# Eight key tiles in eight PSUM banks while the inputs arrive, and a changed transfer order (cross-attention and routed feed-forward, 8 cores)

## Chip, cores and metric

The kernel runs on 8 cores of one Trainium2 chip, each core on one batch element, with no exchange between cores. The metric is the device time in microseconds of the slowest core. Engines: TensorE (PE), VectorE (DVE), ScalarE (ACT), GpSimd (POOL), SyncE (SP, which issues transfers).

## The reference, cut to what matters

For each batch element: x is 224 x 512, ctx 750 x 512, 16 heads of 32.

```
n      = layernorm(x)
q,k,v  = n @ wq.T + bq,  ctx @ wk.T + bk,  ctx @ wv.T + bv      # 512 -> 512 each
scores = (q / sqrt(32)) @ k.T + attn_bias;  masked keys -> lowest float
x      = x + softmax(scores) @ v @ wo.T + bo                    # per head, 224 x 750
y      = layernorm(x)
w      = two nearest of 32 prototypes of y, softmax over their distances
out    = x + sum over both: w * (A[i] @ (B[i] @ y) + bias[i])   # rank 16
```

All of it is float32. The kernel gets that accuracy from three matmuls for each product: operands are split into a high part (rounded to the format that PE multiplies) and a low part (what the rounding left), and high x high, high x low and low x high are accumulated (`PASSES`, L40).

## The kernel before, in words

Each engine has its own instruction list, written out by hand in one function, and the lists meet by semaphores only (`wait_ge` before an instruction, `then_inc` on it). An engine works its list in order, so an instruction that waits holds up all behind it.

*Stage of the inputs.* The context, transposed, comes as four tiles of 128 rows x 750 (`ctx_raw`), and so do the rows of the key weights (`w_raw[KEY]`). The transfers of SP stand in one queue (L281 to L300): mask, first two key weights, x, the other two key weights, the second half of the last context tile (L286), half of the query weights (L287), then bias, value weights, the last column block of the key weights (L294), the rest of the query weights (L296), and constants. ACT issues the other context tiles (L508 to L513), POOL the bias columns (L322). ACT makes the high parts as tiles arrive: weight k, then context k (L514 to L520); then the high part of the first half of the query weights (`high_wq(0)`, L525); then it scales x by its layernorm factors (L534), which needs `shift_ready` from DVE; then come the high parts of the key tiles (`high_key`, L455), of the transposed x (`high_x`, L448), of the value weights (`high_wv`, L529) and of the queries (`high_query`, L461). DVE makes the low parts (`low_ctx` L866, `low_wk` L861), x's mean and variance (`variance`, L647 and L649, then L877 and L878), and the refinement of the inverse root (`refine_root`, L706 to L711) from POOL's first estimate (L394); after these the low parts of keys, x and queries (L662, L654, L668). POOL makes the low parts of the query and value weights (`low_wq`, L399; `low_wv`, L404).

A key tile j is one of four column groups g (four heads, 128 rows of the result) times one of two halves f of the 750 keys (376 and 374). PE holds six of the eight tiles in PSUM banks at once (`K_TILES = 6`: `side_ps`, `out_ps` and the four `score_ps`) and adds the three passes of each context tile as it comes (`first_keys`, `last_keys`, `key_pass` L1040). The fourth column group is not touched here: its weights are not among those loaded first (`KC` = 384 of 512 columns). The other two banks, `prob_ps`, hold PE's warm-up matmuls (`keep_warm`, L985) and then the transposed x.

Then follow two query groups (`query`, L968), the spreading of the mask over rows, the first scores (`quarter_scores`, L1108), and the first value matmuls (L1060).

*Units.* A unit w is one head times one half of the 224 rows, 32 in all. For a unit PE transposes the exponentials (`turn`, L1123, two halves into `prob_ps`), and between the turns of consecutive units it does the scores ahead, value matmuls (units 0 to 11), weighing by values (`weigh`, L1140; `WEIGH_UNITS`), and projections (`project_out`, L1165; `O_UNITS`). The two late key tiles run here: `LATE_KEYS` deals their 24 matmuls (L1033) out over units 12, 13, 14, 16 and 17, into `side_ps`, and their high and low parts are made in units 15 and 17 (`HIGH_KEY_UNITS`).

*POOL behind it.* POOL splits the output weights (`split_out`), then the two feed-forward weights (`split_fb`, `split_fa`, L332 and L334), which share one staging buffer, so each load (L303, L311, L313) waits for the split before it. `split_fb` writes over the key weights and therefore waits for all eight key tiles:

```
eng.wait_ge(key_acc_ready, 2 * NG)      # L376
eng.wait_ge(fb_loaded, 16)
```

After `split_fa` it makes the bias rows (L432, L434, `fb_ready`). DVE's `residual(0)` in unit 29 (L751) waits for these, and the copies of the next units stand behind it in DVE's list.

*End.* Layernorm of the new x, distances, feed-forward down and up, output.

Of the kernel before, what the change touches and what calls it, by code (L numbers as in the profile page):

```python
# [10 lines left out]
ALU = mybir.AluOpType  # L11
# [71 lines left out]
def build(nc, x, ctx_t, bias, mask, w_in_t, b_in, w_out_t, b_out, protos_t, fb_t, fa_t, f_bias, temp, out):  # L83
    with ExitStack() as ctx:
# [123 lines left out]
        key_bank = ring + score_bank + [side_ps, side_ps]  # L208
# [16 lines left out]
        wk_last_loaded = sem("wk_last_loaded")  # L225
        wk_last_hi_ready, wk_last_ready = sem("wk_last_hi_ready"), sem("wk_last_ready")
# [53 lines left out]
        def _(eng):  # L280
            eng.dma_start(mask_u8[:, :], mask.partition_broadcast(1)).then_inc(mask_loaded, 16)  # L281
            for k in range(KT):
                if k == 2:
                    eng.dma_start(x_in[:, :, :], x.rearrange("(c t) e -> t c e", c=TC)).then_inc(x_loaded, 16)
                eng.dma_start(w_raw[KEY][:, k, 0:KC], w_in_t[k * P:(k + 1) * P, E:E + KC]).then_inc(wk_loaded[k], 16)
            eng.dma_start(ctx_raw[:, KT - 1, SH[0]:S], ctx_t[(KT - 1) * P:KT * P, SH[0]:S]).then_inc(ctx_loaded[KT], 16)  # L286
            eng.dma_start(w_raw[QUERY][:, :, 0:2 * P], w_in_t[:, 0:2 * P].rearrange("(k p) e -> p k e", p=P))\  # L287
               .then_inc(wq_loaded[0], 16)
            for c in range(TC):
# [4 lines left out]
            eng.dma_start(w_raw[KEY][:, :, KC:E], w_in_t[:, E + KC:2 * E].rearrange("(k p) e -> p k e", p=P))\  # L294
               .then_inc(wk_last_loaded, 16)
# [25 lines left out]
        def _(eng):  # L321
            eng.dma_start(bias_col[:, :], b_in).then_inc(bias_col_loaded, 16)  # L322
# [89 lines left out]
            eng.tensor_tensor(w_lo[KEY][:, :, KC:E], w_raw[KEY][:, :, KC:E], w_hi[KEY][:, :, KC:E].bitcast(F32),  # L412
                              ALU.subtract).then_inc(wk_last_ready, 1)
# [31 lines left out]
        def _(eng):  # L445
# [65 lines left out]
            for k in range(1, KT - 1):  # L511
                eng.dma_start(ctx_raw[:, k, :], ctx_t[k * P:(k + 1) * P, :]).then_inc(ctx_loaded[k + 1], 16)
            eng.dma_start(ctx_raw[:, KT - 1, 0:SH[0]], ctx_t[(KT - 1) * P:KT * P, 0:SH[0]]).then_inc(ctx_loaded[KT], 16)  # L513
            for k in range(KT):  # L514
                eng.wait_ge(wk_loaded[k], 16)
                nc.scalar.activation(w_hi[KEY][:, k, 0:KC], w_raw[KEY][:, k, 0:KC], ACT.Copy).then_inc(wk_hi_ready, 1)
                for f in range(2 if k == 0 else 1):
                    part = slice(SO[f], SO[f] + SH[f]) if k == 0 else slice(0, S)
                    eng.wait_ge(ctx_loaded[f if k == 0 else k + 1], 32 if k == KT - 1 else 16)
                    nc.scalar.activation(ctx_hi[:, k, part], ctx_raw[:, k, part], ACT.Copy).then_inc(ctx_hi_ready, 1)  # L520
# [32 lines left out]
            eng.wait_ge(wk_last_loaded, 16)  # L553
            nc.scalar.activation(w_hi[KEY][:, :, KC:E], w_raw[KEY][:, :, KC:E], ACT.Copy).then_inc(wk_last_hi_ready, 1)
# [3 lines left out]
            for w in range(UNITS):  # L558
                if w + 1 < UNITS:
                    exp(w + 1)  # L560
                if w == 0:
                    eng.wait_ge(wk_last_ready, 1)
# [3 lines left out]
                if w in HIGH_KEY_UNITS:  # L566
                    high_key(HIGH_KEY_UNITS[w])
# [72 lines left out]
        def _(eng):  # L640
# [231 lines left out]
            eng.wait_ge(bias_col_loaded, 16)  # L872
            nc.vector.tensor_scalar(scaled_bq[:, :], bias_col[:, 0:NG], SCALE, None, ALU.mult).then_inc(scaled_bq_ready, 1)
# [25 lines left out]
            for w in range(UNITS):  # L899
# [12 lines left out]
                if w in HIGH_KEY_UNITS:  # L912
                    low_key(HIGH_KEY_UNITS[w])
# [48 lines left out]
        def _(eng):  # L962
# [24 lines left out]
            def key_pass_waits(k, n):  # L987
# [33 lines left out]

            def late_key_steps(m0, m1):

                for m in range(m0, m1):
                    j, r = divmod(m, 3 * KT)
                    k, (a, c) = r // 3, PASSES[r % 3]
                    if r == 0:
                        if j == 0:
                            eng.wait_ge(wk_last_ready, 1)
                            eng.wait_ge(p2_ready, 1)  # L1030
                        else:
                            eng.wait_ge(k_ready, K_TILES + 1)
# [303 lines left out]
```

## Time and profile before

| | |
|---|---|
| time, median of 3 runs | 131.04 us (130.83 to 132.54) |
| the profiled execution: its time, its span on the slowest core (core 5) | 132.56 us, 130.8 us |
| spans of the eight cores in it | 127.0 to 130.8 us |
| PE busy, share of the span | 120.1 us, 92% |
| DVE, ACT, POOL busy | 64%, 57%, 38% |
| transfers | 9.92 MB read from memory, most of it in the first 26 us |

The span runs from a core's first instruction to its last; the time has what lies around it too. The rows of the timeline give the start in microseconds, the duration, the engine, the line of the kernel, the operation, what it writes and reads, the shapes, and how many equal instructions stand in the row; in brackets is the engine's idle time before it and what ended that. A matmul's end is modelled and matmuls overlap, so the distance of starts tells more of PE than a duration.

### The profile page before, as it was taken

What the parts mean: (1) busy time and instruction counts of PE and PEld (TensorE: products, weight loads), DVE (VectorE), ACT (ScalarE), POOL (GpSimd) and SP (SyncE); (2) the same over time, 40 slices, a digit from 0 to 9 for tenths busy, and PEclk for the clock granted to TensorE, in tenths of its full rate; (3) what the DMA queues carried; (4) which work ended last, traced back from release to release, by engine and by line L of the source; (5) the groups of instructions that cost most, each with busy time, mean ns of one, the idle gap of its engine ahead of it and who ended that gap; (6) DMA issues with size and microseconds to landing.
All of it is one profiled execution on the core that took longest, in us unless ns stands there. A gap on an engine that the chain in (4) does not pass through costs nothing.

```text
span 130.8 us, 3128 instructions; the slowest of 8 cores (127.0 to 130.8 us)
## 1 busy us (share of the span) xinstructions
PE 120.1 (92%) x1161; PEld 98.3 (75%) x1161; DVE 84.3 (64%) x277; ACT 74.8 (57%) x174; POOL 49.8 (38%) x78
## 2 busy tenths in 40 slices
PE   6699699999999999999999799999998869999991
PEld 6699589966888788787878586877777557786790
DVE  0045876798577557556566764998886173578761
ACT  0631769962675585684854936797779625142300
POOL 6200235999299920000000007950099902366100
PEclk9999999999999999999999999999999976999999
DMA  3999999706930073000000000007400000000022
GB/s 88 171 271 286 296 264 298 199 4 184 254 90 0 9 184 128 5 0 0 5 0 5 0 3 0 5 3 183 140 3 5 0 0 3 8 0 0 0 63 77
DMA packets 7281, 10.57 MB, mean 81 GB/s; under 512 B 1185, under 2 KB 3970, under 8 KB 7266
## 3 DMA queue, kind: packets, MB, share of 16 engines
q1 hardware_dynamic: 6514, 9.03, 26.1%
q10 hardware_dynamic: 720, 1.34, 3.7%
q8 instruction: 9, 0.15, 0.5%
q0 software_dynamic: 32, 0.01, 0.2%
q14 instruction: 6, 0.05, 0.1%
HBM read 9.92 MB, written 0.46 MB: 79 GB/s over the span
## 4 chain that ended last, share of the span: by engine, by line
PE 59%; DMA 15%; POOL 13%; ACT 4%; issue 3%; DVE 3%; SPq 1%; DVEq 0%; POOLq 0%; ACTq 0%
PE side_ps L1060 9%; PE prob_ps L1123 9%; DMA w_flat<-in_w_in_t 9%; PE score_ps L1108 6%; DMA w_flat<-in_fa_t 6%; PE out_ps L1060 5%; PE out_ps L1140 4%; POOL w_first L334 4%; POOL w_lo L334 4%; PE side_ps L1033 3%; PE score_ps L1040 3%; PE score_ps L1165 2%; PE side_ps L1192 2%; PE out_ps L968 2%; PE out_ps L1192 2%
## 5 line engine op out<-in xcount | busy, mean ns | idle before, releaser
L470 ACT ACTIVATE scores<-scores,neg_max 112x750 f32<-112x750 f32 x32 | 29.3, 916 | 7.4 <-DVE neg_max L680 7.4
L1123 PE MATMUL prob_ps<-ident,scores 112*125 112x112 f32 x192 | 28.2, 279 | 2.6 <-DVE probs L719 1.8
L1123 PEld LDWEIGHTS prob_ps<-ident,scores 112*125 112x125 f32 x192 | 25.0, 188 | 7.3 <-issue 4.7
L680 DVE CUSTOM_DVE_ANT_0 scores<-score_ps,bias_sb,half_max 112x374 f32<-112x374 f32 x32 | 18.2, 603 | 4.2 <-PE score_ps L1108 4.2
L680 DVE CUSTOM_DVE_ANT_0 scores<-score_ps,bias_sb 112x376 f32<-112x376 f32 x32 | 16.4, 544 | 3.2 <-PE score_ps L1108 3.1
L332 POOL TENSOR_SCALAR w_first<-w_flat 128x512 fp32r<-128x512 f32 x4 | 2.5, 620 | 32.7 <-PE side_ps L1033 32.7
L719 DVE COPY probs<-prob_ps 125x336 f32<-125x336 f32 x20 | 10.1, 505 | 7.3 <-PE prob_ps L1123 7.2
L482 ACT ACTIVATE probs<-prob_ps 125x336 f32<-125x336 f32 x20 | 8.9, 446 | 4.7 <-PE prob_ps L1123 4.6
L334 POOL TENSOR_TENSOR w_lo<-w_flat,w_hi 128x512 fp32r<-128x512 f32 x8 | 10.3, 1283 | 0.7
L866 DVE TENSOR_TENSOR ctx_lo<-ctx_flat,ctx_hi 128x750 fp32r<-128x750 f32 x4 | 3.8, 938 | 8.5 <-ACT ctx_hi L520 8.5
L332 POOL TENSOR_SCALAR w_hi<-w_flat 128x512 fp32r<-128x512 f32 x8 | 5.0, 620 | 10.2 <-DMA w_flat<-in_fa_t 7.7
L1040 PE MATMUL score_ps<-ctx_hi,w_first 128*128 128x376 f32 (+1 forms) x32 | 8.3, 336 | 0.0
L1140 PE MATMUL out_ps<-probs,w_flat 125*32 125x112 f32 x240 | 8.3, 275 | 0.0
L1108 PE MATMUL score_ps<-kh_flat,q_hi 32*112 32x376 f32 (+1 forms) x64 | 6.9, 420 | 1.5 <-DVE neg_max L680 1.1
L719 DVE COPY ctx_flat<-prob_ps 125x336 f32<-125x336 f32 x12 | 6.1, 505 | 3.3 <-PE prob_ps L1123 3.1
L482 ACT ACTIVATE ctx_flat<-prob_ps 125x336 f32<-125x336 f32 x12 | 5.3, 445 | 3.6 <-PE prob_ps L1123 3.4
L1140 PEld LDWEIGHTS out_ps<-probs,w_flat 125*32 125x32 f32 x240 | 5.9, 116 | 1.9 <-issue 1.5
L1060 PE MATMUL side_ps<-w_hi,ctx_hi 128*125 128x512 f32 x16 | 6.7, 416 | 0.0
L1060 PE MATMUL side_ps<-w_hi,ctx_lo 128*125 128x512 f32 x16 | 6.6, 414 | 0.0
L985 PE MATMUL prob_ps<-ones 128*112 128x112 f32 x36 | 5.5, 321 | 1.1 <-DVE ones L643 1.1
L1060 PE MATMUL side_ps<-w_lo,ctx_hi 128*125 128x512 f32 x16 | 6.3, 397 | 0.0
L470 ACT ACTIVATION_READ_ACCUMULATOR scores<-scores,neg_max 112x1 f32 x32 | 6.2, 192 | 0.0
(221 smaller groups left out, 293.8 us busy)
## 6 DMA issues: line engine op xcount, KB each, us to landing
w_flat<-in_w_in_t SPq DMA_DIRECT2D x5, 256.0 KB, 11.8
w_flat<-in_w_in_t SPq DMA_DIRECT2D x2, 512.0 KB, 13.0
w_flat<-in_w_out_t SPq DMA_DIRECT2D x1, 1024.0 KB, 7.5
w_flat<-in_fb_t SPq DMA_DIRECT2D x1, 1024.0 KB, 7.5
w_flat<-in_fa_t SPq DMA_DIRECT2D x1, 1024.0 KB, 7.5
x_in<-in_x SPq DMA_DIRECT2D x2, 448.0 KB, 9.1
w_flat<-in_w_in_t SPq DMA_DIRECT2D x4, 192.0 KB, 9.0
ctx_flat<-in_ctx_t ACTq DMA_DIRECT2D x2, 375.0 KB, 9.1
```

The source lines that it names most:

```text
L332: eng.tensor_scalar(dst_hi, src, 1.0, 0.0, ALU.mult, ALU.add).then_inc(hi_done, 1)
L334: eng.tensor_tensor(dst_lo, src, dst_hi.bitcast(F32), ALU.subtract).then_inc(done, 1)
L470: nc.scalar.activation(scores[:, w % NSC, :], scores[:, w % NSC, :], ACT.Exp, bias=neg_max[:, w:w + 1], scale=-1.0, accum_out=sums[:, w:w ...
L482: nc.scalar.activation(probs_sb[q % NPB][:, h * ST + BT:(h + 1) * ST, :], prob_ps[1][0:SW, 0:BT * TW].rearrange("p (s t) -> p s t", s=BT), ...
L680: nc.vector.tensor_tensor_reduce(out=scores[:, w % NSC, cols], in0=score_bank[h][0:TW, 0:SH[f]], in1=bias_sb[:, QUARTERS[q][1], cols], sca ...
L719: nc.vector.tensor_copy(probs_sb[q % NPB][:, h * ST:h * ST + BT, :], prob_ps[0][0:SW, 0:BT * TW].rearrange("p (s t) -> p s t", s=BT))\
L985: nc.tensor.matmul(x_bank[1][0:TW, 0:TW], ones[:, :], ones[:, :], start=True, stop=True)
L1040: return nc.tensor.matmul(key_bank[j][:, 0:SH[f]], (w_hi, w_lo)[a][KEY][:, k, g * P:(g + 1) * P], (ctx_hi, ctx_lo)[c][:, k, SO[f]:SO[f] + ...
L1060: last = nc.tensor.matmul(value_bank[s][0:SW, :], (ctx_hi, ctx_lo)[a][:, k, s * SW:(s + 1) * SW], (w_hi, w_lo)[c][VALUE][:, k, :], start=( ...
L1108: last = nc.tensor.matmul(score_bank[h][0:TW, 0:SH[f]], (q_hi, q_lo)[a][rows, g, c * TW:(c + 1) * TW], (k_hi, k_lo)[b][rows, g, SO[f]:SO[f ...
L1123: last = nc.tensor.transpose(prob_ps[j][0:SW, s * TW:(s + 1) * TW], scores[:, w % NSC, (BT * j + s) * SW:(BT * j + s + 1) * SW], ident[0:T ...
L1140: last = nc.tensor.matmul(out_ps[h * D:(h + 1) * D, c * TW:(c + 1) * TW], v_sb[:, s, (g * HG + h) * D:(g * HG + h + 1) * D], probs_sb[q % ...
```

## The change

`K_TILES` becomes 8, and the banks of the tiles are `prob_ps`, then `side_ps` and `out_ps`, then the four `score_ps`. The key weights come in whole rows of 512 columns, and the tiles of the fourth group accumulate with the others. The late key steps, their tables, their transfer and their split go. The second half of context tile 1 moves to SP's queue, as that of tile 3 has been. The mask is issued behind the second key weight, x behind the third, the bias columns by SP behind the last context half. As x's transposes use banks of key tiles 0 and 1, each waits for that tile's low part; ACT makes four key tiles' high parts ahead of x's, and DVE the low parts likewise. DVE makes `low_ctx(2)` and `low_wk(2)` ahead of x's statistics, and `low_wk(3)` ahead of the refinement of the root. The low weights are waited for before the third pass instead of the second; three warm-up matmuls go.

```diff
-WARM_LOW = 3
-K_TILES = 6
-KC = 3 * P
+K_TILES = 2 * NG
+SHARED_CHUNKS = (1, KT - 1)
-LATE_KEYS = {12: (0, 4), 13: (4, 8), 14: (8, 12), 16: (12, 18), 17: (18, 24)}
-HIGH_KEY_UNITS = {15: 6, 17: 7}
...
-        key_bank = ring + score_bank + [side_ps, side_ps]
+        key_bank = prob_ps + ring + score_bank
...
 # SP
-            eng.dma_start(mask_u8[:, :], mask.partition_broadcast(1)).then_inc(mask_loaded, 16)
             for k in range(KT):
                 if k == 2:
+                    eng.dma_start(mask_u8[:, :], mask.partition_broadcast(1)).then_inc(mask_loaded, 16)
+                if k == KT - 1:
                     eng.dma_start(x_in[:, :, :], x.rearrange("(c t) e -> t c e", c=TC)).then_inc(x_loaded, 16)
-                eng.dma_start(w_raw[KEY][:, k, 0:KC], w_in_t[k * P:(k + 1) * P, E:E + KC]).then_inc(wk_loaded[k], 16)
-            eng.dma_start(ctx_raw[:, KT - 1, SH[0]:S], ctx_t[(KT - 1) * P:KT * P, SH[0]:S]).then_inc(ctx_loaded[KT], 16)
+                eng.dma_start(w_raw[KEY][:, k, :], w_in_t[k * P:(k + 1) * P, E:2 * E]).then_inc(wk_loaded[k], 16)
+                if k in SHARED_CHUNKS:
+                    eng.dma_start(ctx_raw[:, k, SH[0]:S], ctx_t[k * P:(k + 1) * P, SH[0]:S]).then_inc(ctx_loaded[k + 1], 16)
+            eng.dma_start(bias_col[:, :], b_in).then_inc(bias_col_loaded, 16)
...
-            eng.dma_start(w_raw[KEY][:, :, KC:E], ...).then_inc(wk_last_loaded, 16)
...
 # POOL
-            eng.dma_start(bias_col[:, :], b_in).then_inc(bias_col_loaded, 16)
...
-            eng.wait_ge(wk_last_hi_ready, 1)
-            eng.tensor_tensor(w_lo[KEY][:, :, KC:E], ...).then_inc(wk_last_ready, 1)
...
 # ACT
-            high_key(0)
+            for j in range(4):
+                high_key(j)
             for c in range(TC):
                 high_x(c)
-            high_key(1)
+            high_key(4)
             high_wv(0)
-            for j in range(2, 4):
+            for j in range(5, 7):
                 high_key(j)
             high_wv(1)
-            for j in range(4, K_TILES):
-                high_key(j)
+            high_key(7)
             high_wv(2)
...
-            eng.wait_ge(wk_last_loaded, 16)
-            nc.scalar.activation(w_hi[KEY][:, :, KC:E], w_raw[KEY][:, :, KC:E], ACT.Copy).then_inc(wk_last_hi_ready, 1)
...
 # DVE
-            eng.wait_ge(bias_col_loaded, 16)
-            nc.vector.tensor_scalar(scaled_bq[:, :], bias_col[:, 0:NG], SCALE, None, ALU.mult).then_inc(scaled_bq_ready, 1)
+            low_ctx(2)
+            low_wk(2)
             eng.wait_ge(x_loaded, 16)
             for c in range(TC):
                 variance(c, c, x_in[:, c, :])
...
-            low_ctx(2)
-            low_wk(2)
             low_ctx(3)
+            low_wk(3)
             refine_root()
-            low_wk(3)
-            low_key(0)
+            eng.wait_ge(bias_col_loaded, 16)
+            nc.vector.tensor_scalar(scaled_bq[:, :], bias_col[:, 0:NG], SCALE, None, ALU.mult).then_inc(scaled_bq_ready, 1)
+            for j in range(4):
+                low_key(j)
             for c in range(TC):
                 low_x(c)
-            for j in range(1, K_TILES):
+            for j in range(4, K_TILES):
                 low_key(j)
...
 # PE
                 if n == 1:
                     eng.wait_ge(ctx_ready, k + 1)
+                if n == 2:
                     eng.wait_ge(wk_ready, k + 1)
...
-                    if k == 0 and n == 1:
-                        keep_warm(WARM_LOW)
...
-                    eng.wait_ge(k_ready, g + 1)
+                    eng.wait_ge(k_ready, g + 3)
...
-                        eng.wait_ge(k_ready, 2 * NG)
+                        eng.wait_ge(p2_ready, 1)
...
-            last_keys(0, 2)
+            last_keys(0, 5)
             eng.wait_ge(ident_ready, 1)
             for c in range(TC):
+                eng.wait_ge(k_ready, c + 1)
                 eng.wait_ge(xn_ready, c + 1)
                 turn_rows(x_in, c, x_bank[c]).then_inc(xt_ps_ready, 1)
-            last_keys(2, K_TILES)
+            last_keys(5, K_TILES)
...
-                if w in LATE_KEYS:
-                    late_key_steps(*LATE_KEYS[w])
```

The functions `late_key_steps`, and the uses of `KC` in `low_wk` and in the high parts of the key weights, go with it.

## Rows read from the trace of the kernel before

**Rows 1.** All cores: span in us, mean granted clock of TensorE.

```profile
core 3: 129.9 us, clock 1.000
...
core 5: 130.8 us, clock 0.985
...
core 7: 127.0 us, clock 0.999
```

**Rows 2.** Windows, core 5: busy us of engines (instructions), clock, DMA share, GB/s.

```profile
107.00:108.00 1.00, 1.00 (x4) 0.61 (x3) 0.36 (x3) 0.60 (x2) 0.00 (x0) 0.50 0.03 8
```

**Rows 3.** Timeline, core 5, PE: transposes of units 12, 18, 29, 30 and 31.

```profile
63.42 0.91 PE L1123 MATMUL prob_ps<-ident,scores 112*125 112x112 f32 x6
...
79.70 0.91 PE L1123 MATMUL prob_ps<-ident,scores 112*125 112x112 f32 x6
...
100.91 0.48 PE L1123 MATMUL prob_ps<-ident,scores 112*125 112x112 f32 x3
...
102.45 0.91 PE L1123 MATMUL prob_ps<-ident,scores 112*125 112x112 f32 x6
...
105.85 0.99 PE L1123 MATMUL prob_ps<-ident,scores 112*125 112x112 f32 x6 [1.79 <-DVE probs L719]
```

**Rows 4.** Timeline, core 5: POOL's first split of fb, DVE's residual(0).

```profile
79.15 0.62 POOL L332 TENSOR_SCALAR w_first<-w_flat 128x512 fp32r<-128x512 f32 x1 [32.70 <-PE side_ps L1033]
...
104.58 0.69 DVE L753 CUSTOM_DVE_ANT_0 w_flat<-side_ps,x_in 112x512 f32<-112x512 f32 x1 [2.65 <-POOL ctx_hi L434]
```

**Rows 5.** Chain that ended last, core 5: start us, us, what (instructions).

```profile
78.02 1.06 PE side_ps L1033 x6
...
87.00 7.54 DMA w_flat<-in_fa_t
```

**Rows 6.** Timeline, core 7, PE: transposes of unit 30.

```profile
102.23 0.91 PE L1123 MATMUL prob_ps<-ident,scores 112*125 112x112 f32 x6
```

**Rows 7.** Timeline, core 5, ACT, stage of the inputs.

```profile
13.99 0.52 ACT L516 ACTIVATE w_first<-w_flat 128x384 fp32r<-128x384 f32 x1 [3.57 <-DMA w_flat<-in_w_in_t]
...
17.48 1.06 ACT L525 ACTIVATE w_hi<-w_flat 128x1024 fp32r<-128x1024 f32 x1 [1.12 <-DMA w_flat<-in_w_in_t]
...
19.86 0.57 ACT L455 ACTIVATE kh_flat<-side_ps,bias_col 128x376 fp32r<-128x376 f32 x1
...
25.39 0.49 ACT L461 ACTIVATE q_hi<-side_ps,scaled_bq 128x224 fp32r<-128x224 f32 x1
```

**Rows 8.** Timeline, core 5, DVE, stage of the inputs.

```profile
12.64 0.69 DVE L647 BATCH_NORM_STATS2 stats<-x_in 112x6 f32<-112x512 f32 x1 [0.70 <-DMA x_in<-in_x]
...
15.26 0.94 DVE L866 TENSOR_TENSOR ctx_lo<-ctx_flat,ctx_hi 128x750 fp32r<-128x750 f32 x1 [0.49 <-ACT ctx_hi L520]
...
16.12 0.55 DVE L861 TENSOR_TENSOR w_first<-w_flat,w_first 128x384 fp32r<-128x384 f32 x1
...
17.44 0.15 DVE L706 TENSOR_TENSOR nwt<-rstd 112x2 f32<-112x2 f32 x1
...
18.22 0.16 DVE L711 TENSOR_TENSOR shift<-nmean,nwt 112x2 f32<-112x2 f32 x1
```

**Rows 9.** Timeline, core 5, PE: third context tile's first matmul, first scores.

```profile
15.38 0.41 PE L1040 MATMUL side_ps<-ctx_hi,w_first 128*128 128x376 f32 x1 [1.07 <-ACT ctx_hi L520]
...
26.46 0.43 PE L1108 MATMUL score_ps<-kh_flat,q_hi 32*112 32x376 f32 x4 [0.17 <-issue]
```

**Rows 10.** Timeline, POOL and DVE: core 0 (three rows), core 7, core 2.

```profile
94.99 1.28 POOL L334 TENSOR_TENSOR w_lo<-w_flat,w_hi 128x512 fp32r<-128x512 f32 x1
95.36 1.04 DVE L742 SCALAR_TENSOR_TENSOR xt_lo<-attn,bias_col,xt_hi 128x112 fp32r<-128x112 f32 x1
...
110.01 0.33 DVE L742 SCALAR_TENSOR_TENSOR xt_lo<-attn,bias_col,xt_hi 128x112 fp32r<-128x112 f32 x1 [0.46 <-ACT xt_hi L505]
...
18.36 2.64 POOL L399 TENSOR_TENSOR w_lo<-w_flat,w_hi 128x1024 fp32r<-128x1024 f32 x1 [1.68 <-ACT w_hi L525]
...
19.30 2.40 POOL L399 TENSOR_TENSOR w_lo<-w_flat,w_hi 128x1024 fp32r<-128x1024 f32 x1 [3.60 <-ACT w_hi L525]
```

More of the change, by code:

```diff
@@ L224, in build @@
         ctx_loaded = [sem(f"ctx_loaded{n}") for n in range(KT + 1)]
-        wk_last_loaded = sem("wk_last_loaded")
-        wk_last_hi_ready, wk_last_ready = sem("wk_last_hi_ready"), sem("wk_last_ready")
         wq_loaded = [sem(f"wq_loaded{i}") for i in range(2)]
@@ L510, in _ @@
                 eng.dma_start(ctx_raw[:, 0, part], ctx_t[0:P, part]).then_inc(ctx_loaded[f], 16)
-            for k in range(1, KT - 1):
-                eng.dma_start(ctx_raw[:, k, :], ctx_t[k * P:(k + 1) * P, :]).then_inc(ctx_loaded[k + 1], 16)
-            eng.dma_start(ctx_raw[:, KT - 1, 0:SH[0]], ctx_t[(KT - 1) * P:KT * P, 0:SH[0]]).then_inc(ctx_loaded[KT], 16)
+            for k in range(1, KT):
+                own = slice(0, SH[0]) if k in SHARED_CHUNKS else slice(0, S)
+                eng.dma_start(ctx_raw[:, k, own], ctx_t[k * P:(k + 1) * P, own]).then_inc(ctx_loaded[k + 1], 16)
             for k in range(KT):
                 eng.wait_ge(wk_loaded[k], 16)
-                nc.scalar.activation(w_hi[KEY][:, k, 0:KC], w_raw[KEY][:, k, 0:KC], ACT.Copy).then_inc(wk_hi_ready, 1)
+                nc.scalar.activation(w_hi[KEY][:, k, :], w_raw[KEY][:, k, :], ACT.Copy).then_inc(wk_hi_ready, 1)
                 for f in range(2 if k == 0 else 1):
                     part = slice(SO[f], SO[f] + SH[f]) if k == 0 else slice(0, S)
-                    eng.wait_ge(ctx_loaded[f if k == 0 else k + 1], 32 if k == KT - 1 else 16)
+                    eng.wait_ge(ctx_loaded[f if k == 0 else k + 1], 32 if k in SHARED_CHUNKS else 16)
                     nc.scalar.activation(ctx_hi[:, k, part], ctx_raw[:, k, part], ACT.Copy).then_inc(ctx_hi_ready, 1)
@@ L560, in _ @@
                     exp(w + 1)
-                if w == 0:
-                    eng.wait_ge(wk_last_ready, 1)
                 if w == 1:
@@ L565, in _ @@
                 copy(w)
-                if w in HIGH_KEY_UNITS:
-                    high_key(HIGH_KEY_UNITS[w])
                 if w % HG == 0 and w:
@@ L860, in low_wk @@
                 eng.wait_ge(wk_hi_ready, k + 1)
-                nc.vector.tensor_tensor(w_lo[KEY][:, k, 0:KC], w_raw[KEY][:, k, 0:KC],
-                                        w_hi[KEY][:, k, 0:KC].bitcast(F32), ALU.subtract).then_inc(wk_ready, 1)
+                nc.vector.tensor_tensor(w_lo[KEY][:, k, :], w_raw[KEY][:, k, :],
+                                        w_hi[KEY][:, k, :].bitcast(F32), ALU.subtract).then_inc(wk_ready, 1)
             def low_ctx(k):
@@ L911, in _ @@
                 add_in_slot(w, *second)
-                if w in HIGH_KEY_UNITS:
-                    low_key(HIGH_KEY_UNITS[w])
                 if w in QUERY_UNITS:
@@ L1013, in last_keys @@
                 if j0 == 0:
-                    key_pass_waits(k, 0)
-                    key_pass_waits(k, 1)
+                    for n in range(len(PASSES)):
+                        key_pass_waits(k, n)
                 for j in range(j0, j1):
@@ L1020, in last_keys @@
                     last.then_inc(key_acc_ready, 1)
[L1022 to L1032, printed above, removed]
-                    last = nc.tensor.matmul(side_ps[:, 0:SH[j]], (w_hi, w_lo)[a][KEY][:, k, KC:E],
-                                            (ctx_hi, ctx_lo)[c][:, k, SO[j]:SO[j] + SH[j]],
-                                            start=(r == 0), stop=(r == 3 * KT - 1))
-                    if r == 3 * KT - 1:
-                        last.then_inc(key_acc_ready, 1)
             def key_pass(j, g, f, k, a, c, start, stop):
```

4 lines of the change are left out of this document (removed).

## Prediction

> **What bounds the kernel now.** I read the view of all cores first. Spans differ by 3.8 us, and the slowest core is one of those whose mean clock is under 1 [rows 1]. On core 5 the clock fell in one place: 1.5% of 130.8 us is 2.0 us, about what four microseconds at half clock lose, and the windows show such a stretch, at 0.50 (the lower of the clock's two levels, 1.2 of 2.4 GHz), behind 106 us [rows 2]. In front of it the timeline of PE has 1.79 us of idle time that ended on a copy of VectorE (DVE) [rows 3]. That copy stood behind `residual(0)` (L753), which had waited 2.65 us for GpSimd (POOL), L434 [rows 4]. The chain of waits leads back along POOL: `split_fa`, the load of `fa` (7.54 us), `split_fb`, and then the last key tile on PE, for which POOL had idled 32.7 us [rows 4, 5]. So the two late key tiles cost twice: as 24 matmuls inside the units, and as a late POOL chain at the end. Core 7 hardly has the second: from the same transpose (unit 30) to its end it takes 127.0 - 102.23 = 24.8 us [rows 1, 6]; core 5 takes 130.8 - 102.45 = 28.35.
>
> Between them PE bounds the units (it is busy nearly without a gap). In the stage of the inputs PE waits for data, and its successor is a chain through ScalarE (ACT) and DVE: x's scale, the key tiles' high and low parts, x's, then the queries [rows 7, 8, 9].
>
> **The change, part by part.** I work on core 5, span 130.8 us; its execution took 132.56, so 1.76 lies around the span. The median of the runs shown is 131.04, so this execution was 1.5 longer than typical. The late wait (below) differs from core to core, and I take that the 1.5 lies in it: a sum without it then fits both.
>
> *The late wait.* `split_fb` waits for the eighth key tile (L376), which now comes before the queries. POOL had been idle for it from 46.45 to 79.15, and from 79.15 to `residual(0)` its chain took 25.4 us, the load of `fa` included [rows 4, 5]. With a front 5 us later POOL is free at 52; if the load of `fb` begins only then, 7.5 more; so it is through near 85. `residual(0)` was wanted at 101.9 (104.58 - 2.65): 17 us of cover. Gain on core 5: 28.35 - 24.8 = 3.55. But the slowest core will then be another one (core 3 has 129.9 at full clock [rows 1]), and I give back 0.5 for the spread of starts.
>
> *The units.* Units 12 to 17 hold the late matmuls: 79.70 - 63.42 = 16.28 us. Units 18 to 28, with the same turns, scores and weighing and with projections in place of keys, take 100.91 - 79.70 = 21.21, or 1.93 each [rows 3]. Six at that rate are 11.6: gain 4.7. Bounds: the 24 matmuls are 6 in 1.06 us, 0.177 each, 4.25 [rows 5]; if ACT and DVE come late in half a microsecond of it, 3.7; if the units run gapless on PE, 5.7. The key parts on ACT and DVE go too (two of each), inside this difference.
>
> *The front, in transfers.* On the SP queue x ended 832 KB into the queue at 12.64, and the third key weight 1024 KB in, at 13.99 [rows 7, 8]. Now the third key weight ends after 955 KB (three weights of 256, half a context tile of 187) and x behind it after 1403. By bytes that is 13.5; the mask's issue in front of the first weight is gone (0.4), and ACT's queue carries 187 KB less beside it: I take 13.0 (12.3 to 13.5). x lands near 14.1 (both queues have then brought 2529 KB; 3228 had come by 17.48 [rows 7], about 209 KB per us from 2 us on).
>
> *The front, on DVE.* This is where I see the price. Today DVE does x's statistics while it waits for the third tile (12.64 to 14.77, where its idle time in front of 15.26 begins: 2.13 us), and the scale's refinement before the last low weight [rows 8]. Now the statistics stand behind the third tile, and the refinement behind the fourth. Third weight 13.0; high parts on ACT (0.65 and 0.8) to 14.4; `low_ctx(2)` 0.86 (15.26 to 16.12) and `low_wk(2)` to 15.9 (16.12 to 17.44 holds one of 384 columns and another `low_ctx`, so 0.46, and 0.61 for 512); statistics to 18.05; `low_ctx(3)`, `low_wk(3)` to 19.5; POOL's root, which has to wait for the first of these, to 19.6; refinement 0.94 (17.44 to 18.38 now) to 20.6. The scale comes 2.2 later.
>
> *The collision.* Today the refinement is over (18.38) before POOL begins `low_wq(0)` (18.6 on core 5). That begins when ACT has the high part of the query weights: these land 256 KB later, 256/209 = 1.2 us, so 17.48 becomes 18.7, the end 19.75. POOL then starts 2.4 us of reading SBUF in the middle of DVE's five small refinement steps (19.65 to 20.6). What the traces show of such a meeting: on core 0 a DVE instruction with two SBUF inputs took 1.04 us instead of 0.33 and ended just behind a POOL instruction that had begun before it; on core 7 POOL's `low_wq(0)` took 2.64 instead of 2.40 when DVE's `low_wk(3)` was running [rows 10]. Who is later waits until the other is done. So what is left of the refinement waits about 2.2, and the scale comes at 22.8, 4.4 later than now. If only as much is lost as the longest row lost (0.7), it is 2.9; if POOL is late enough, 2.2. I take 4.4, since in the rows the wait lasts to the end of the other instruction, and this one is 2.4 long.
>
> The Trainium skill ("SBUF — State Buffer", section "SBUF: two separate sides") says that DVE and POOL share a port pair as an exclusive lock for the whole instruction, for a DVE instruction with two SBUF inputs only against a POOL one that reads SBUF. By it low key and low x, which read PSUM and one SBUF tile, pass freely, and the sum is the one below; by the 0.7 of the rows alone it would be 128.3.
>
> *The rest of the front.* From x's scaling ACT goes in one chain to the first query: 19.86 (first key) to 25.39, 5.53 us for six keys, two x and three value weights [rows 7]. Two more keys at half a microsecond add 1.0; about 0.4 of waiting for PE goes, as four keys now stand ahead of x. Front: 4.4 + 0.6 = +5.0; the first scores move from 26.46 to 31.5 [rows 9]. PE has 96 key matmuls at 0.177: 24 end at 11, then it waits for the second context tile (its SP half ends 699 KB into that queue, by the two rows above near 11.3, then 0.8 on ACT) to 12.1, and five of the last tiles are done at 22.9. It then waits some 2.6 for x and the banks, so its own load is covered by that much. Bounds of the front: +1.6 (early weight, no collision) to +6 (late weight, and a low clock behind the wait of 2.6).
>
> *At nothing.* Mask on SP behind three loads: needed by the spread, 17 us after it lands. Bias columns on SP behind the last context half, near 16, needed at 20; if late, the first key waits as long. POOL's freed DMA issue (0.76), the dropped three warm-up matmuls and the low weights waited for one pass later: PE waits for data there. Wider high parts on ACT (0.13 each) lie in its waits for loads. The eight banks are emptied before x's transposes and the scores by waits counted above. High and low parts of the late weights (0.62 on ACT, 1.28 on POOL) have no one waiting.
>
> Sum: 130.8 - 3.55 + 0.5 + 5.0 - 4.7 = 128.05, and 1.76 around it: 129.8.
>
> **Rivals.** *A, no collision.* The third weight lands before 12.3, or the query weights a microsecond later than I think, and the refinement is through. For it: the order is decided by half a microsecond, and today every core gets through. Against: DVE's delay is 2.2 and POOL's only 1.2, and one core out of eight is enough. Time: 129.8 - 2.2 = 127.6.
>
> *B, slower: the clock falls at the start.* PE's wait before the second tile lasts long enough for the clock to drop, and the matmuls of two tiles run at half clock: 48 at 0.17 more, 8.2, less the 2.6 of cover: 135.4. It decides from about 2.6 us of loss on, some 5 us at the low level. For it: the drop behind 1.79 us of idle time [rows 2, 3]. Against: core 5 waited 1.07 in front of its third tile [rows 9], and its mean clock leaves nothing for a drop there.
>
> *C, the late wait stays*, because POOL's chain is held by something else: 129.8 + 3.05 = 132.9. Against it are 17 us of cover.
>
> **How the numbers follow.** Forecast 0.58, A 0.32, B 0.06, C 0.04. The forecast alone spans 128.1 to 131.9 (front up to 6 and units down to 3.7 add 2.0). The range goes down to 126.8, which is A with 0.8 of its own spread, and leaves about one in ten on each side. A measurement of this kernel tells about 2% from no change: 128.4 and 133.7 against 131.04. Faster: 0.28 of A and 0.08 of the forecast, 0.36. Slower: 0.05 of B, 0.01 each of C and the forecast, 0.07. The rest, 0.57, is within.
>
> **What would show it.** Right: the first scores near 31.5 on core 5; a refinement step of DVE of two microseconds beside POOL's `low_wq(0)`; units 12 to 17 in 11 to 12 us; no wait in front of `residual(0)`, the clock at 1 behind it. Wrong: a refinement of 0.94 (A); units of over 12.6 us, so that keys were not what filled them; PE bound in the front, with no wait in front of x's transposes; a clock under 1 before 20 us (B).

## The result, and the profile after

The changed kernel takes 130.31 us (median of 20 runs, 129.13 to 132.19) beside 132.46 for the kernel before (20 runs on the same chips); the ratio is 0.9889, with a 95% interval of 0.9851 to 0.9927. That is a gain of 1.1%, real by its interval and within the 2% that count as no change. The forecast was 129.8, in the class "within 2%".

The profiled execution of the changed kernel is a long one (132.19), in which one die shows the lower mean clock; what is said of the clock below is therefore tested again in the profiles of the experiments.

All cores (span, mean granted clock), beside [rows 1]:

```profile
core 0: 130.4 us, clock 0.974
...
core 4: 126.7 us, clock 0.997
core 5: 128.4 us, clock 0.987
...
core 7: 126.8 us, clock 1.000
```

The spans spread by 3.7 us, as they did before, but the first scores now begin between 31.12 (core 4) and 33.79 (core 0). Two cores are worth reading closely: core 4, which lost almost nothing to the clock, and core 0, the slowest. Timeline of PE on core 4: first scores, transposes of units 12, 18, 29 and 30, beside [rows 3, 6, 9]:

```profile
31.12 0.43 PE L1075 MATMUL score_ps<-kh_flat,q_hi 32*112 32x376 f32 x4
...
68.03 0.91 PE L1090 MATMUL prob_ps<-ident,scores 112*125 112x112 f32 x6
...
79.51 0.88 PE L1090 MATMUL prob_ps<-ident,scores 112*125 112x112 f32 x6
...
100.33 0.48 PE L1090 MATMUL prob_ps<-ident,scores 112*125 112x112 f32 x3
...
101.87 0.91 PE L1090 MATMUL prob_ps<-ident,scores 112*125 112x112 f32 x6
```

Against core 5 of before the front is 31.12 - 26.46 = 4.7 later (core 4's own first scores of before come at 26.46 too). Units 12 to 17 take 79.51 - 68.03 = 11.48 where they took 16.28: 4.8 less. From unit 30 to the end it is 126.7 - 101.87 = 24.8 where it was 28.35: 3.5 less. The three differences make -3.6; the span fell by 4.1 (130.8 to 126.7), so 0.5 lies elsewhere.

The late wait is gone. Timeline of DVE on core 4, `residual(0)`, with no bracket for a wait, beside [rows 4]:

```profile
101.26 0.68 DVE L739 CUSTOM_DVE_ANT_0 w_flat<-side_ps,x_in 112x512 f32<-112x512 f32 x1
```

What it gained is given back in the stage of the inputs. Timeline of core 0, all engines, beside [rows 7, 8]:

```profile
17.81 0.94 DVE L852 TENSOR_TENSOR ctx_lo<-ctx_flat,ctx_hi 128x750 fp32r<-128x750 f32 x1
...
18.06 1.86 POOL L389 TENSOR_TENSOR rstd<-veps,minus_half 112x2 f32<-112x2 f32 x1 [8.34 <-DVE veps L864]
...
18.66 0.69 DVE L847 TENSOR_TENSOR w_first<-w_flat,w_first 128x512 fp32r<-128x512 f32 x1
...
19.89 2.40 POOL L394 TENSOR_TENSOR w_lo<-w_flat,w_hi 128x1024 fp32r<-128x1024 f32 x1
...
19.95 2.35 DVE L692 TENSOR_TENSOR nwt<-rstd 112x2 f32<-112x2 f32 x1 [0.60 <-POOL rstd L389]
...
22.93 0.16 DVE L697 TENSOR_TENSOR shift<-nmean,nwt 112x2 f32<-112x2 f32 x1
...
23.13 0.81 ACT L526 ACTIVATE x_in<-x_in,shift,nwt 112x512 f32<-112x512 f32 x1 [3.81 <-DVE shift L697]
```

A product of two columns by 112 rows takes 2.35 us, where it took 0.15 [rows 8]: it began 0.06 us behind POOL's `low_wq(0)` and ended with it. All eight cores have one such step of 2.28 to 2.39 us, the first to the fourth of the five, whichever stood next when POOL began. On core 3 it is the third, a step with one tile and two constants (timeline of DVE):

```profile
20.07 2.37 DVE L694 TENSOR_SCALAR nwt<-nwt 112x2 f32<-112x2 f32 x1
```

On core 0 the scale of x comes at 23.13. PE is idle from 22.36 on: x's transposes are next in its list, and the last nine key matmuls (tiles 5 to 7, begun at 27.26) stand behind them. Timeline of PE on core 0, first of x's transposes and first scores:

```profile
25.85 1.73 PE L959 MATMUL prob_ps<-ident,x_in 112*128 112x112 f32 x8 [3.49 <-DVE kl_flat L648]
...
33.79 0.43 PE L1075 MATMUL score_ps<-kh_flat,q_hi 32*112 32x376 f32 x3
```

Windows of PE on core 0 (window, length, busy us and instructions of PE, granted clock, DMA share, GB/s):

```profile
22.00:24.00 2.00, 0.36 (x3) 1.00 1.11 317
24.00:26.00 2.00, 0.15 (x1) 0.76 0.59 132
26.00:28.00 2.00, 2.00 (x10) 0.50 0.01 3
28.00:30.00 2.00, 2.00 (x8) 0.50 0.00 0
30.00:32.00 2.00, 2.00 (x11) 0.53 0.00 0
```

Behind a wait of 3.49 us PE works for six microseconds at 0.50, the lower level. On core 4 the same wait is 2.51 us and the clock stays at 1. So the slowest core's front is 33.79 - 26.46 = 7.3 later. Its units 12 to 17 (83.19 - 71.03 = 12.2) and its end (130.4 - 105.57 = 24.8) gain 4.1 and 3.5: 7.3 - 4.1 - 3.5 = -0.3, and its span is 0.4 below the slowest of before.

That compares slowest with slowest. Core 0 by itself lost time, as it had hardly any late wait to get rid of. Rows of core 0 before: all cores, then the timeline of PE, first scores and transposes of unit 30:

```profile
core 0: 129.0 us, clock 1.000
...
27.01 0.43 PE L1108 MATMUL score_ps<-kh_flat,q_hi 32*112 32x376 f32 x4 [0.17 <-issue]
...
103.45 0.91 PE L1123 MATMUL prob_ps<-ident,scores 112*125 112x112 f32 x6
```

Its front is 6.8 later, its units gain 4.1, and its end, 25.55 before and 24.8 now, gains 0.7; about 0.5 is gained elsewhere, and its span goes from 129.0 to 130.4.

### The profile page after: what moved, and what is told of

It is laid out like the page before. It is cut to its first block, busy times and chain, and to the rows that moved or that the text cites. A ratio compares the mean times of both kernels' runs of the same rounds, so it can differ in the third digit from the quotient of the medians.

```text
span 130.4 us, 3110 instructions; the slowest of 8 cores (126.7 to 130.4 us)
## 1 busy us (share of the span) xinstructions
PE 119.9 (92%) x1155; PEld 100.1 (77%) x1155; DVE 87.3 (67%) x277; ACT 74.8 (57%) x173; POOL 49.1 (38%) x76
## 4 chain that ended last, share of the span: by engine, by line
PE 65%; DVE 12%; DMA 8%; issue 6%; ACT 4%; POOL 1%; SPq 1%; DVEq 0%; ACTq 0%; POOLq 0%
PE prob_ps L1090 15%; DMA w_flat<-in_w_in_t 8%; PE score_ps L1075 8%; PE side_ps L1027 7%; PE out_ps L1107 6%; PE out_ps L1027 5%; DVE scores L666 3%; PE score_ps L1132 2%; PE side_ps L1159 2%; PE out_ps L1159 2%; PE out_ps L953 2%; PE score_ps L1184 2%; PE score_ps L1007 2%; PE side_ps L1184 2%; DVE nwt L692 2%
## 5 line engine op out<-in xcount | busy, mean ns | idle before, releaser
L1090 PE MATMUL prob_ps<-ident,scores 112*125 112x112 f32 x192 | 28.2, 279 | 1.6 <-ACT scores L462 0.8
L339 POOL TENSOR_SCALAR v<-squares_sum 112x1 f32<-112x1 f32 x2 | 0.4, 192 | 30.1 <-ACT bo_row L584 30.1
L329 POOL TENSOR_TENSOR w_lo<-w_flat,w_hi 128x512 fp32r<-128x512 f32 x8 | 10.3, 1286 | 0.7
L1007 PE MATMUL score_ps<-ctx_hi,w_first 128*128 128x376 f32 (+1 forms) x32 | 9.6, 372 | 0.0
L399 POOL TENSOR_TENSOR w_lo<-w_flat,w_hi 128x512 fp32r<-128x512 f32 x4 | 5.1, 1286 | 8.8 <-ACT w_hi L521 8.8
L1107 PE MATMUL out_ps<-probs,w_flat 125*32 125x112 f32 x240 | 7.8, 263 | 0.0
L1107 PEld LDWEIGHTS out_ps<-probs,w_flat 125*32 125x32 f32 x240 | 5.4, 109 | 1.7 <-issue 1.0
L1007 PEld LDWEIGHTS score_ps<-ctx_hi,w_first 128*128 128x128 f32 x32 | 6.7, 215 | 0.0
```

Of the source, the lines that this page charges most:

```text
L329: eng.tensor_tensor(dst_lo, src, dst_hi.bitcast(F32), ALU.subtract).then_inc(done, 1)
L1007: return nc.tensor.matmul(key_bank[j][:, 0:SH[f]], (w_hi, w_lo)[a][KEY][:, k, g * P:(g + 1) * P], (ctx_hi, ctx_lo)[c][:, k, SO[f]:SO[f] + ...
L1090: last = nc.tensor.transpose(prob_ps[j][0:SW, s * TW:(s + 1) * TW], scores[:, w % NSC, (BT * j + s) * SW:(BT * j + s + 1) * SW], ident[0:T ...
L1107: last = nc.tensor.matmul(out_ps[h * D:(h + 1) * D, c * TW:(c + 1) * TW], v_sb[:, s, (g * HG + h) * D:(g * HG + h + 1) * D], probs_sb[q % ...
```

## The experiments

All kernels are the changed one with one edit. Lines of the kernel behind an added line shift by it (by one for e1, e4, e7 and e8, three for e3, seven for e6 behind its helper).

| kernel | median us | ratio to the kernel before | 95% interval |
|---|---|---|---|
| changed | 130.31 | 0.9889 | 0.9851 to 0.9927 |
| e1_pool_waits | 127.33 | 0.9683 | 0.9606 to 0.9760 |
| e2_x_early | 127.63 | 0.9689 | 0.9588 to 0.9791 |
| e3_zero_warm | 129.36 | 0.9841 | 0.9764 to 0.9918 |
| e6_one_input | 130.16 | 0.9889 | 0.9782 to 0.9995 |
| e4_late_fb | 134.34 | 1.0266 | 1.0190 to 1.0343 |
| e5_unit_load | 133.58 | 1.0205 | 1.0129 to 1.0280 |
| e7_both | 127.25 | 0.9722 | 0.9651 to 0.9793 |
| e8_again (e1) | 127.54 | 0.9732 | 0.9675 to 0.9788 |

The first four kernels below ask about the front; the next two about the two gains; the last two about what to keep.

**e1_pool_waits: the collision taken away by a wait on POOL.**

```diff
+            eng.wait_ge(shift_ready, 1)
             low_wq(0)
```

> POOL waits for the shift of x before its first low part of the query weight (one wait added; nothing else changes). Theory (the front's excess is the refinement's step held beside POOL, 2.2 us, and the half clock behind PE's longer wait): no refinement step above 0.3 us, the five steps take about 1 us, scale of x starts near 20.8 on core 0 (23.1 now), PE's wait before x's transposes falls from 1.7..3.5 us to at most 1.3, granted clock 1 from 22 to 32 on every core, first scores at 29.0 to 29.8 on all cores (31.1 to 33.8 now), units unchanged, so the time falls by 2.2 (core 4, no clock loss) to 4 us (core 0): 127.5, ratio to the kernel before near 0.965. Rival 1 (the front is bound by key and query weights, the collision only fills a wait): first scores and time as now, 130.3, ratio 0.989. Rival 2 (the clock falls whatever the wait): time falls by 2.2 only, clock 0.5 for some 3 us around 22 to 30 on several cores, ratio near 0.973.

Measured: 127.33, ratio 0.9683, its interval wholly below the changed kernel's. Timeline of core 0:

```profile
19.25 0.16 DVE L693 TENSOR_TENSOR nwt<-rstd 112x2 f32<-112x2 f32 x1 [0.60 <-POOL rstd L389]
...
20.05 0.16 DVE L698 TENSOR_TENSOR shift<-nmean,nwt 112x2 f32<-112x2 f32 x1
...
20.24 1.52 ACT L527 ACTIVATE x_in<-x_in,shift,nwt 112x512 f32<-112x512 f32 x2 [0.83 <-DVE shift L698]
20.29 2.39 POOL L394 TENSOR_TENSOR w_lo<-w_flat,w_hi 128x1024 fp32r<-128x1024 f32 x1 [1.07 <-DVE shift L698]
```

All cores:

```profile
core 0: 125.0 us, clock 0.999
core 1: 123.7 us, clock 1.000
...
core 3: 125.6 us, clock 1.000
```

The five steps take 0.96 us (19.25 to 20.21), the scale starts at 20.24, the longest wait of PE before x's transposes on any core is 0.53 us, and the first scores come at 28.2 to 30.1 (29.0 to 29.8 expected; core 3's 30.1 is later, as its first key matmul starts at 7.08 and core 1's at 5.97). No core has a mean clock under 0.999. POOL loses 1.07 us by the wait, which costs nothing: behind it PE waits for POOL's low parts for 0.3 us at most, as in the changed kernel. So one instruction of 2.4 us in the wrong place cost the kernel about 3 us of median. How much of that is the wait itself and how much the clock behind it, e1 does not tell; e3 below bears on it.

**e2_x_early: the same collision taken away from the other side.** The transfer of x stands ahead of the third key weight again, x's statistics ahead of the third low parts, the refinement ahead of `low_wk(3)`.

```diff
-                if k == KT - 1:
+                if k == 2:
                     eng.dma_start(x_in[:, :, :], ...
...
-            low_ctx(2)
-            low_wk(2)
             eng.wait_ge(x_loaded, 16)
...
+            low_ctx(2)
+            low_wk(2)
             low_ctx(3)
-            low_wk(3)
             refine_root()
+            low_wk(3)
```

> One part of the change undone: x is transferred ahead of the third key weight and its statistics stand ahead of the third low parts, refinement ahead of the last low key weight, as in the kernel before. Theory (x's place in the order decides, through the collision): refinement at about 17.5 to 18.3, ahead of POOL's low query weight (19.6 at the earliest), no step above 0.3 us; scale of x right behind ACT's high query weight at 19.6, PE's wait before the transposes at most 1.2 us, first scores near 28.8 to 29.5, third key weight about 1 us later and not on the path; time about 127.3, ratio near 0.963. Rival 1 (the late third weight costs what x gains, PE waits for keys instead): first scores near 30.5 to 31, ratio 0.98 to 0.99. Rival 2 (collision unimportant): as now, 0.989.

Measured: 127.63, ratio 0.9689. Timeline of core 0:

```profile
17.15 0.16 DVE L692 TENSOR_TENSOR nwt<-rstd 112x2 f32<-112x2 f32 x1
...
17.93 0.16 DVE L697 TENSOR_TENSOR shift<-nmean,nwt 112x2 f32<-112x2 f32 x1
...
19.15 1.50 ACT L526 ACTIVATE x_in<-x_in,shift,nwt 112x512 f32<-112x512 f32 x2
19.32 2.40 POOL L394 TENSOR_TENSOR w_lo<-w_flat,w_hi 128x1024 fp32r<-128x1024 f32 x1 [2.97 <-ACT w_hi L517]
```

No step collides, PE has no idle time in front of x's transposes on any core, and the first scores come at 27.5 to 30.3. The theory's time holds. Rival 1 has a part of truth on core 5: its third key weight gets its high part only at 14.16 (12.10 in the changed kernel), its transposes begin at 24.10 and its first scores at 30.01, in a span of 125.6. The longest span, core 6 with 126.0, has another reason: PE stood idle 2.16 us in front of its first key matmul. Windows of PE on core 6:

```profile
6.00:8.00 2.00, 0.78 (x3) 0.85 0.95 266
8.00:10.00 2.00, 2.00 (x11) 0.50 0.93 270
```

The clock is at its lower level for about three microseconds there, while the keys are what bounds the front on this core.

**e3_zero_warm: the collision left, PE's wait filled.** Twelve matmuls with a weight of zeros add nothing to the open eighth key tile.

```diff
             last_keys(0, 5)
             eng.wait_ge(ident_ready, 1)
+            eng.wait_ge(zeros_ready, 1)
+            for _ in range(12):
+                nc.tensor.matmul(key_bank[7][:, 0:SH[1]], zeros[:, :], ctx_hi[:, 0, ...], start=False, stop=False)
```

> Twelve matmuls with a zero weight add nothing to the still open eighth key tile in PE's wait before x's transposes (about 2 us of work in a wait of 1.7 to 3.5); the collision stays. Theory (the clock falls because PE stands idle there): refinement step still 2.2 to 2.4 us and scale near 22.5 to 23, but granted clock 1 from 22 to 32 on all cores (or on all whose left wait is under 1.7), first scores 31.0 to 31.7 on every core, no spread by clock; slowest core 1.5 to 2.5 us shorter, core 4 unchanged; time 128.5 to 129, ratio near 0.978. Rival (the fall belongs to the core or the moment, not to the wait): cores 0, 1, 2, 3 at 0.5 for 3 us as now, time 130.3, ratio 0.989.

Measured: 129.36, ratio 0.9841. By time alone this is not told apart from the changed kernel (its interval holds 0.9889), but the windows are plain. Core 0, the same stretch as above:

```profile
24.00:26.00 2.00, 2.00 (x14) 1.00 0.93 214
26.00:28.00 2.00, 2.00 (x17) 1.00 0.07 22
28.00:30.00 2.00, 2.00 (x17) 1.00 0.00 0
```

All eight cores have a mean clock of 1.000. A refinement step is still held 2.25 to 2.36 us on every core, x's transposes still begin at 24.4 to 26.2, and the first scores come at 30.4 to 32.1, a wider spread than expected; the median is 0.4 above its range. Core 0's come at 32.13 with the transposes 0.4 later than in the changed kernel, so the matmuls between them take 5.9 us instead of 7.9. The fall of the clock belongs to PE's idle time, and the median puts about 1 us on it.

That 1 us is too little, because the filler has a price of its own. Where PE waits, the transposes begin 0.71 us behind the start of DVE's first low key tile (25.14 and 25.85 on core 0 of the changed kernel). In e3 that tile starts at 24.14 on core 0, but the twelve matmuls take 2.19 us from 24.20 on and the transposes come at 26.23: 1.4 us later than the wait alone would have them, on the core with the longest span there (128.0). On core 6, the second longest, it is 0.7, on core 4 0.4; the other five still wait. What the clock costs without this, no run shows.

**e6_one_input: what kind of instruction is held.** The four products of two small tiles become products with a per-row scalar, column by column; the third step (a product and a sum with constants) stays.

```diff
-                newton_step_done(nc.vector.tensor_tensor(nwt[:, 0, :], rstd[:, :], rstd[:, :], ALU.mult), 1)
+                newton_step_done(times(nwt[:, 0, :], rstd[:, :], rstd[:, :]), 2)
...
+                        last = nc.vector.tensor_scalar(out[:, c:c + 1], a[:, c:c + 1], b[:, c:c + 1], None, ALU.mult)
```

> The refinement's four products of two tiles are written as products with a per-row scalar, one column at a time (nine small instructions for five). Theory (only an instruction with two tile operands in SBUF is held beside POOL's product): no step above 0.3 us though POOL's low query weight runs at the same time; the steps take about 1.8 us, scale near 21.2 to 21.5 on core 0, PE's wait at most 1.9, first scores 29.5 to 30.5; time 128 to 128.5, ratio near 0.972. Rival 1 (any VectorE instruction on SBUF is held): one step of about 2 us again, the shift 0.8 later than now, time 130.5 to 131.5, ratio 0.99 to 1.0. Rival 2 (the collision does not bind): 130.3.

Measured: 130.16, ratio 0.9889. Timeline of core 0:

```profile
19.26 2.38 POOL L394 TENSOR_TENSOR w_lo<-w_flat,w_hi 128x1024 fp32r<-128x1024 f32 x1
19.32 0.34 DVE L694 TENSOR_SCALAR nwt<-rstd 112x1 f32<-112x1 f32 x2 [0.60 <-POOL rstd L389]
19.69 0.34 DVE L694 TENSOR_SCALAR nwt<-nwt,veps 112x1 f32<-112x1 f32 x2
20.06 1.61 DVE L701 TENSOR_SCALAR nwt<-nwt 112x2 f32<-112x2 f32 x1
```

The theory falls, and rival 1 is not right either. The four products with a per-row scalar pass beside POOL at 0.17 us each. What is held, for 1.61 us here and 2.03 on core 3, is the step that was not rewritten: one tile of 112x2 with two constants, no second tile at all. So "two tile operands in SBUF" is not the whole condition. The profile of the changed kernel had said so before the experiment, on the cores that the theory was not read from: core 3's row above is this step, held 2.37 us (2.28 on core 2).

One held step is enough to keep the time: 130.16 is a little under rival 1's range and on rival 2's 130.3. Rival 2, that the collision does not bind, is ruled out by e1 and e2.

The Trainium skill ("SBUF — State Buffer", section "Who interferes with whom") has a second case beside the two inputs: a `tensor_scalar` may use both port pairs for one tile, and is then locked out as well. The two forms here agree with it: 112x2 with constants was held, 112x1 with scalars was not. Whether the size or the kind of scalar made the difference was not tried.

**e4_late_fb: the late wait put back.**

```diff
             def split_fb():
                 eng.wait_ge(key_acc_ready, 2 * NG)
+                eng.wait_ge(exp_done, 20)
```

> POOL's split of the second factor is held back to the place it had before: it waits for the exponentials of the first twenty units (about 80.2 us on core 4 where it began near 55 to 58 now); nothing else changes. POOL's chain to the bias rows took 23.2 us now (58.70 to 81.9) and 25.4 before (79.15 to 104.58), so it ends at 103.4 to 105.6 on core 4, where the residual of the first rows is wanted at 101.26. Theory (the late wait cost its own length, and the change took it away): the residual waits 2.1 to 4.3 us for POOL's bias rows on every core, the units before it unchanged, the time rises by 2 to 4 us to 132.5 to 134.5, ratio 1.00 to 1.02. Rival (slack behind it hid the wait, what the change gained came from the units alone): the wait is there but the time rises by under 1 us, ratio 0.985 to 0.997. Rival 2: PE, idle by it, has half its clock behind it as well, some 2 us more, 135 to 136.

Measured: 134.34, ratio 1.0266: in the theory's range of time and just above its range of ratio, but only by way of the slower half of the cores, where rival 2's low clock comes as well. DVE, `residual(0)` on core 0 and on core 3, then PE behind it on core 0:

```profile
106.01 0.69 DVE L740 CUSTOM_DVE_ANT_0 w_flat<-side_ps,x_in 112x512 f32<-112x512 f32 x1 [3.66 <-POOL ctx_hi L427]
...
103.03 0.69 DVE L740 CUSTOM_DVE_ANT_0 w_flat<-side_ps,x_in 112x512 f32<-112x512 f32 x1 [1.31 <-POOL ctx_hi L427]
...
107.27 1.57 PE L1091 MATMUL prob_ps<-ident,scores 112*125 112x112 f32 x6 [2.73 <-DVE probs L706]
```

All cores:

```profile
core 0: 133.5 us, clock 0.962
...
core 3: 127.7 us, clock 1.000
...
core 5: 127.6 us, clock 1.000
```

On cores 1, 3, 5 and 7 the wait is 1.3 us and the spans are 127.6 to 129.1; on cores 0, 2, 4 and 6 it is 2.64 to 3.66 and the spans are 131.3 to 133.5. Core 0's clock is 0.50 from 108 to 112. From `residual(0)` to the end core 0 takes 27.5 us, core 3 24.7: 2.8 us on top of the wait itself. With this goes the load of `fa`, for which POOL waits 5.87 to 7.16 us on the even cores and 5.13 to 5.40 on the odd ones. So a late wait is paid for twice where it is long: the waits of 1.3 us left PE idle for under half a microsecond, and the clock at 1.

**e5_unit_load: the late matmuls put back into the units, without the rest of the late tiles.**

```diff
+                if w == 12:
+                    eng.wait_ge(p2_ready, 1)
+                for _ in range({12: 4, 13: 4, 14: 4, 16: 6, 17: 6}.get(w, 0)):
+                    nc.tensor.matmul(side_ps[:, 0:SH[0]], k_hi[:, 1, 0:P], k_hi[:, 1, SO[0]:SO[0] + SH[0]],
+                                     start=True, stop=True)
```

> The 24 matmuls of the late key group come back into units 12, 13, 14, 16 and 17 as matmuls whose result nobody reads (376 columns each, into the same bank), without their evictions and splits. 24 x 0.17 us = 4.1 us of PE work. Theory (PE bounds these units, so the change gained what PE's late matmuls took): units 12 to 17 on core 4 take 15 to 15.8 us instead of 11.48, time 133.5 to 134.5, ratio near 1.015. Rival (the evictions and waits of the late tiles on ScalarE and VectorE made the units long, PE had room): units 12 to 17 take 11.5 to 13 us, time 130.3 to 131.8, ratio 0.99 to 1.0.

Measured: 133.58, ratio 1.0205. Timeline of PE on core 4, transposes of units 12 and 18:

```profile
68.43 0.91 PE L1090 MATMUL prob_ps<-ident,scores 112*125 112x112 f32 x6
...
83.87 0.91 PE L1090 MATMUL prob_ps<-ident,scores 112*125 112x112 f32 x6
```

The stretch is 15.44 us, 3.96 more than the 11.48 of the changed kernel: 0.165 for each of the 24 matmuls. That leaves 0.8 of the 4.8 that the units gained. The work of the late tiles on ACT and DVE is a likely owner, but no run tried it apart. PE bounds the units.

**e7_both: POOL's wait and the early x together.**

> POOL waits for the shift of x (as in e1_pool_waits) and x is early (as in e2_x_early). Theory (one cause, removed twice: with either alone PE hardly waits before x's transposes, key matmuls bound the front): no gain of one over the other, first scores 27.5 to 30.3, time 127.0 to 127.6, ratio 0.966 to 0.969. Rival (two causes that add up): 125.5 to 126.3, ratio near 0.955.

Measured: 127.25, ratio 0.9722, with first scores at 27.4 to 30.6. All cores:

```profile
core 0: 124.2 us, clock 1.000
...
core 3: 126.3 us, clock 0.986
```

By its interval it is no faster than either alone, as one cause removed twice would have it, and the rival's 0.955 lies outside the interval. Core 3, the longest, has the low clock of e2's core 6, from 8 us on.

**e8_again: e1's kernel, measured again.**

> The kernel of e1_pool_waits again, in more rounds and beside the other two: time 127.3, ratio 0.966 to 0.971.

Measured: 127.54, ratio 0.9732, some 0.002 above the expected range and inside the interval of the first time. In its profile core 3, the longest with 126.0, has the same low clock from 8 us on as e2's core 6 and e7's core 3, behind 2.09 us of idle time before its first key matmul; so the late start of one core is not a matter of x's place in the queue. This version (or e2's) beats both kernels: 2 to 4% below the kernel before, by both intervals. The one line of e1 is the simplest form of it.

## Why the prediction was right, and where it missed

The time (129.8 against 130.31) and the class were right, and the likeliest case was the one that came. Part of the closeness is luck. Twenty runs put the kernel before at 132.46, so its profiled execution (132.56) was a typical one and not 1.5 longer than typical; the sum starts from that span and is not moved by it, but against 132.46 the forecast is a gain of 2.0%, on the line to "faster", where 1.1% came. And the sum has no term for the low clock in the front. Without that clock e3 has 129.36, so the sum was some 0.4 too high without the clock and is 0.5 too low with it. By its steps:

- *Late wait, -3.55.* Right in place and size: 24.8 from unit 30 to the end on core 0 and core 4, 28.35 before. It is so for the slowest core only: core 0 had 0.7 of it to gain. e4 puts a wait back and gets a longer end with it, so the wait and the low clock behind it are the cause, not a shift of work. The cover of 17 us was rather more: POOL is done by 82 on core 0, 23 us ahead of `residual(0)`.
- *Units, -4.7.* Right: -4.8 on core 4, -4.1 on core 0 (each core took 16.3 before). e5 puts 4.0 of it on PE's matmuls alone, between the forecast's bounds of 3.7 and 5.7. On core 0 0.76 us is lost again in front of unit 18, where a DVE instruction that took 0.45 elsewhere took 1.12 beside POOL's L426 (on cores 2, 5 and 6 it took 1.33, 1.11 and 0.90 beside the same line); that this is the same lock was not tried.
- *Collision.* Right in place and size (2.28 to 2.39 us, 2.2 forecast), and e1 and e2 show by two independent edits that it decides. The condition of two tile operands was too narrow: e6, and cores 2 and 3 of the changed kernel, show a step with one tile held too. The sum didn't hang on it.
- *The front, +5.0: the step that was mis-sized.* On the cores without a low clock it is right (core 4: +4.7; core 7: 31.26, +4.8). On core 5, for which the sum was made, it is 31.86, +5.4, and on the slowest core it is +7.3, or +6.8 against that core's own row before. The sum took 2.6 us of wait before x's transposes as harmless cover for PE's own work, and put the clock behind that wait only into the upper bound of +6. The waits were 1.69 to 3.49 us, and on six of eight cores the clock fell behind them, for 3 to 6 us. e3 removes the fall: all clocks at 1.000, some 1 us of median, with the filler's own price still in it. It should have been a term of the likeliest case, since the rows of before held a fall behind 1.79 us of idle time [rows 2, 3]. The allowance of 0.5 for the spread of starts was also too small: the first scores differ by 2.7 us from the best core to the slowest, and by 1.9 us in e1 (28.17 to 30.10), where no clock falls.
- *A smaller miss inside the front:* POOL's root was to be ready 0.1 us behind `low_wk(3)`. It took 1.86 us instead of 0.72 (L389 above) and DVE stood idle 0.60 for it. The third key weight made up for it, as it came earlier than the 13.0 of the forecast (ACT starts its high part at 12.08 to 12.97 on the eight cores); the scale starts at 22.28 to 23.18, with 22.8 forecast.
- *Rival A, no collision, 127.6,* is what the kernel does without that one meeting: e1, e2, e7 and e8 have 127.3 to 127.6. *Rival B* didn't come (the clock is at 1 from 8 to 24 us on all cores), but its mechanism did, at the wait before x's transposes, and in e2, e7 and e8 at the start of one core, ahead of the first tile and not the second. *Rival C* didn't come; its price, 132.9, was below what e4 measured with a wait of up to 3.66.

## What to carry to other kernels

When a change reorders a stage, lay the small instructions of a dependent chain beside the long instructions of the engine that can hold them up, GpSimd for VectorE in this kernel: here 0.16 us of arithmetic became 2.4, and a wait that held the long one back by a microsecond gave 3 us. Idle time of the matmul engine is no free cover: count what its clock does behind it, on the slowest core, before a wait like the 1.7 to 3.5 us here is put down as cover. And what is saved late (7.6 to 8.3 us on the two cores read here, units and end together, each against the slowest core of before) shows in the time only as far as the front doesn't spend it.

## What the runs showed of the hardware that had not been expected

- *POOL is held as DVE is.* The root of 112x2 values took 0.72 us before (on seven cores; 1.29 on core 7) and 1.85 to 1.86 on all cores in the changed order, where it began 0.25 us into `low_ctx(3)` with `low_wk(3)` right behind: it ended 0.57 us behind the end of the second (19.92 against 19.35 on core 0). It didn't get in between two DVE instructions that followed each other without a gap. In e7 on core 0 three such instructions followed each other (`low_ctx`, `low_wk`, `low_ctx`, to 17.43), and the root took 2.70 us, to 18.00.
- *The clock and idle time.* Before x's transposes it fell behind waits of 3.49, 3.04, 2.54, 2.28, 2.10 and 1.69 us, and not behind waits of 2.51 (core 4) and 1.78 (core 7). In e6 it fell behind 3.04, 2.69, 2.41 and 2.25, and not behind 2.56, 2.38, 2.21 and 2.06. Where it fell in the changed kernel it stayed at 0.50 while PE worked without a gap for 3 to 4 us, on core 0 for 6. What tells these cases apart stays open; no wait of under 1 us before these transposes (e1, e2, e3) was followed by a fall.
- *One load, different lengths.* In e4's profiled execution the load of `fa` kept POOL waiting 5.1 to 5.4 us on the odd cores and 5.9 to 7.2 on the even ones, and the wait at the end, 1.3 against 2.6 to 3.7, went with it. It is no property of a core's number: in the kernel before, core 5 waited 7.72 us for that load and core 2 5.38, and in e4's second execution the long cores were 0, 3, 4 and 6.
